# Bias products in four row groups of the array, and earlier transposes, in a mixture-of-experts layer

**Trace summary.** How to read it: one execution, slowest core, us unless ns; L and a number is a source line. 1 busy time by engine, 2 the same in 40 slices (tenths; PEclk the granted TensorE clock), 3 DMA queues, 4 the chain that set the end, 5 groups by cost and what they waited for, 6 DMA issues and landing times.

```text
span 324.3 us, 4126 instructions
## 1 busy us (share of the span) xinstructions
PE 289.7 (89%) x1448; PEld 188.4 (58%) x1448; DVE 124.6 (38%) x354; ACT 82.3 (25%) x150; POOL 73.1 (23%) x74
## 2 busy tenths in 40 slices
PE   3998989999999999999999998999999999999000
PEld 3887967778877778788877743333334444333000
DVE  1494434665403334565414443145231111110085
ACT  3526355554311132243211221100111111111000
POOL 0034230000000000036132224460344555522100
PEclk9999999999999999999999999965999999999855
DMA  7970000000000000081199439398599999941398
GB/s 276 355 261 0 2 0 1 3 0 0 0 34 32 34 32 0 3 345 46 55 369 389 181 87 372 85 331 333 187 333 335 396 419 415 373 185 49 115 393 318
DMA packets 17317, 57.91 MB, mean 179 GB/s; under 512 B 4288, under 2 KB 5952, under 8 KB 13072
## 3 DMA queue, kind: packets, MB, share of 16 engines
q1 hardware_dynamic: 11664, 46.75, 38.1%
q0 software_dynamic: 4192, 8.43, 7.5%
q10 hardware_dynamic: 1440, 2.46, 2.0%
HBM read 51.04 MB, written 10.85 MB: 191 GB/s over the span
## 4 chain that ended last, share of the span: by engine, by line
PE 86%; DMA 6%; DVE 4%; ACT 1%; SPq 1%; issue 1%; POOLq 0%; DVEq 0%; ACTq 0%
PE bank L1142 26%; PE bank L1048 25%; PE bank L1179 13%; PE bank L970 5%; PE bank L1115 4%; DMA parts<-r_tab 4%; PE bank L1092 3%; PE bank L1056 3%; PE bank L1077 2%; PE bank L980 2%; PE bank L1063 1%; DMA xp<-in_xp 1%; SPq L455 1%; DVE tern L698 1%; DVE xT L843 1%
## 5 line engine op out<-in xcount | busy, mean ns | idle before, releaser
L1142 PE MATMUL bank<-wbuf,xT 128*64 128x512 f32 (+2 forms) x352 | 85.8, 608 | 3.0 <-DVE xT L843 3.0
L1142 PEld LDWEIGHTS bank<-wbuf,xT 128*64 128x64 f32 (+2 forms) x352 | 27.4, 142 | 44.0 <-issue 40.1
L469 POOL DMA_INDIRECT slots<-kept,sid x16 | 15.9, 994 | 124.2 <-DVE sid L810 121.2
L843 DVE COPY xT<-bank 128x512 f32<-128x512 f32 x23 | 15.9, 692 | 63.2 <-PE bank L1115 56.9
L648 ACT ACTIVATE res<-bank,recs 128x512 f32<-128x512 f32 x23 | 15.8, 687 | 91.5 <-PE bank L1142 91.5
L1179 PE MATMUL bank<-md,hhi 128*128 128x512 f32 x88 | 38.3, 436 | 0.0
L1048 PE MATMUL bank<-y0hi,mg 128*128 128x512 f32 x88 | 36.1, 410 | 1.1 <-issue 1.1
L484 POOL DMA_INDIRECT r_tab<-res,recs x23 | 23.3, 1015 | 51.1 <-ACT res L648 49.8
L1179 PE MATMUL bank<-md,hlo 128*128 128x512 f32 x88 | 34.5, 392 | 0.0
L1048 PE MATMUL bank<-y0lo,mg 128*128 128x512 f32 x88 | 34.4, 391 | 0.0
L1048 PE MATMUL bank<-y0hi,mu 128*128 128x512 f32 x88 | 34.2, 389 | 0.0
(11 more groups left out here) (163 smaller groups left out, 304.9 us busy)
## 6 DMA issues: line engine op xcount, KB each, us to landing
wbuf<-in_w SPq DMA_DIRECT2D x32, 1024.0 KB, 7.4
parts<-r_tab SPq DMA_DIRECT2D x8, 512.0 KB, 6.9
acc<-in_x SPq DMA_DIRECT2D x1, 2048.0 KB, 14.6
y_tab<-yv SPq DMA_DIRECT2D x8, 256.0 KB, 2.7
out<-acc ACTq DMA_DIRECT2D x8, 256.0 KB, 6.0
base<-in_base SPq DMA_DIRECT2D x3, 352.0 KB, 5.0
xp<-in_xp SPq DMA_DIRECT2D x1, 1040.0 KB, 10.1
slots<-in_pads SPq DMA_DIRECT2D x1, 576.0 KB, 15.7
```

The costliest lines, as they stand in the source:

```text
L469: pool.indirect_dma_start(out=slots, out_offset=bass.IndirectOffsetOnAxis(ap=sid[:, j, k:k + 1], axis=0), in_=rec[:, j, k], in_offset=None ...
L843: nc.vector.tensor_copy(xT[half_][:].rearrange("p c t -> p (c t)"), bank_[:]).then_inc(xt_done, 1)
L1142: v = mm(RS[t % 2][p0:p0 + w], xT[t % 2][:, c, p0:p0 + w], wbuf[buffer(r)][:, c], start=(c == 0), stop=(c == DC - 1))
```

**Starting point.**

| what | value |
|---|---|
| time, median of 3 runs | 325.36 us |
| profiled execution | 326.13 us, span 324.3 us |
| TensorE matmul busy | 289.7 us (89%) |
| VectorE, ScalarE, GpSimd busy | 124.6, 82.3, 73.1 us |
| TensorE on the chain that ended last | 86% of the span |
| bias products' line (L1092) on that chain, from 190 us on | 8.2% |
| granted TensorE clock, 204 to 210 us | 1.00 |
| granted clock, 210 to 216, 216 to 222, 222 to 228 us | 0.74, 0.50, 0.62 |
| granted clock, 228 to 246 us | 1.00 |

**Reference program.**

```python
logits = xf @ gate_w.T
w, idx = jax.lax.top_k(logits, 2)
w = jax.nn.softmax(w, axis=-1)
combine = zeros((T, 32)).at[arange(T)[:, None], idx].add(w)
for W, b, c in zip(expert_w, expert_b, combine.T):
    acc = acc + c[:, None] * (xf @ W.T + b)
x = x + acc
```

**Patch.** The weights of four token tiles (4 x 32 columns) are transposed at once, so that tile q of a half lies on partitions 32q to 32q+31; the bias rows are held four times, once in each group of 32 partitions. The four bias products of a half run from these groups into four banks. The second half's bias products and the later `hist` move behind products of the expert tiles, the copies on VectorE are put in the same order, and the transposes of tiles 0 to 3 move between the pieces of earlier products.

```diff
-        combT = put("combT", [E, NT, P], F32, r_t)
+        combT = put("combT", [P, 2, P], F32, r_t)
-        eb = own("eb", [E, D], F32)
+        eb = own("eb", [P, D], F32)
-        EBB = DN
+        EBB = DN + [BT, BY]
...
             def add_bias(j):
-                dve.wait_ge(eb_mm, j + 1)
-                nc.vector.tensor_tensor(acc[:, j], acc[:, j], EBB[j % 2][:], ALU.add).then_inc(acc2_done, 1)
+                dve.wait_ge(eb_mm, j // TPH + 1)
+                nc.vector.tensor_tensor(acc[:, j], acc[:, j], EBB[j % TPH][:], ALU.add).then_inc(acc2_done, 1)
...
                     if j == NT - 1:
+                        xt_evac(0, 0, XT[1])
                         choose(j - 1)
-                        xt_evac(0, 0, XT[1])
...
+            xt_evac(1, 1, XT[1])
             choose(NT - 1)
-            xt_evac(1, 1, XT[1])
...
-            for j in range(NT):
-                add_bias(j)
-            for t in range(FIRST, FIRST + 2):
-                xt_evac(t, t % 2, XT[t % 2])
+            for half in range(2):
+                for j in range(TPH):
+                    add_bias(TPH * half + j)
+                for t in range(FIRST + 2 * half, FIRST + 2 * half + 2):
+                    xt_evac(t, t % 2, XT[t % 2])
...
-            def bias(j):
-                if j >= 2:
-                    pe.wait_ge(acc2_done, j - 1)
-                mm(EBB[j % 2][:], combT[:, j], eb[:], start=True, stop=True).then_inc(eb_mm, 1)
+            def bias(half):
+
+                if half == 1:
+                    pe.wait_ge(acc2_done, TPH)
+                for q in range(TPH):
+                    rows_ = slice(E * q, E * (q + 1))
+                    v = mm(EBB[q][:], combT[rows_, half], eb[rows_], start=True, stop=True)
+                v.then_inc(eb_mm, 1)
...
-                for t in range(TPH):
-                    v = nc.tensor.transpose(COMBT[half][0:E, P * t:P * (t + 1)], comb[:, TPH * half + t], ident)
-                v.then_inc(combt_mm, 1)
+                nc.tensor.transpose(COMBT[half][:, 0:P], comb[:, TPH * half:TPH * (half + 1)].rearrange("p t e -> p (t e)"),
+                                    ident).then_inc(combt_mm, 1)
...
-                    steps[HC - 1] = (transposes, 0)
+                    steps[HC - 5] = (transposes, 0)
...
             product(0, 1, 2)
+            transposes(1)
             yt(NT - 1)
             product(0, 2, 3)
             logits(NT - 1)
-            product(0, 3, 4)
-            transposes(1)
+            product(0, 3, DC)
+            product(1, 0, 1)
             positions(NT - 1)
-            product(1, 0, DC)
+            product(1, 1, 2)
+            transposes(2)
+            product(1, 2, DC)
             weights_across(1)
-            transposes(2)
-            product(2, 0, DC)
+            product(2, 0, 2)
             transposes(3)
+            product(2, 2, DC)
             product(3, 0, DC)
             pe.wait_ge(eb_in, 16)
             pe.wait_ge(combt_done, 2)
-            for j in range(NT):
-                bias(j)
+            bias(0)
             transposes(FIRST)
-            hist(BY[0:E, 0:E], E, NT, cnt_mm)
             transposes(FIRST + 1)
             product(FIRST, 0, DC)
+            bias(1)
             transposes(FIRST + 2)
             product(FIRST + 1, 0, DC)
             transposes(FIRST + 3)
+            pe.wait_ge(acc2_done, NT)
+            hist(BY[0:E, 0:E], E, NT, cnt_mm)
+            product(FIRST + 2, 0, DC)
...
-    out["eb"] = i["L1_ffn_expert_b"]
+    out["eb"] = np.tile(i["L1_ffn_expert_b"], (TPH, 1))
```

More of the change, by code:

```diff
@@ L607, in combt_evac @@
                     act.wait_ge(hlo_done, 2 * HC)
-                nc.scalar.activation(combT[:, TPH * half:TPH * (half + 1)].rearrange("e j t -> e (j t)"),
-                                     COMBT[half][0:E, :], ACT.Copy).then_inc(combt_done, 1)
+                nc.scalar.activation(combT[:, half], COMBT[half][:, 0:P], ACT.Copy).then_inc(combt_done, 1)
             def weight_tanh(j):
@@ L917, in _ @@
             nc.vector.engine_nop().then_inc(more_done, 1)
-            for t in range(FIRST + 2, FIRST + 4):
+            for t in range(FIRST + 4, FIRST + 6):
                 xt_evac(t, t % 2, XT[t % 2])
@@ L926, in _ @@
             nc.vector.engine_nop().then_inc(before_done, 1)
-            xt_evac(FIRST + 4, FIRST % 2, XT[FIRST % 2])
+            xt_evac(FIRST + 6, FIRST % 2, XT[FIRST % 2])
             dve.wait_ge(list_mm, 1)
@@ L945, in _ @@
             nc.vector.engine_nop().then_inc(todo_done, 1)
-            for t in range(FIRST + 5, TS):
+            for t in range(FIRST + 7, TS):
                 xt_evac(t, t % 2, XT[t % 2])
@@ L1229, in _ @@
             transposes(FIRST + 3)
+            pe.wait_ge(acc2_done, NT)
+            hist(BY[0:E, 0:E], E, NT, cnt_mm)
+            product(FIRST + 2, 0, DC)
+            transposes(FIRST + 4)
+            product(FIRST + 3, 0, DC)
+            transposes(FIRST + 5)
             pe.wait_ge(more_done, 1)
             mm(BY[0:E, 4 * E:4 * E + 1], cf[0:E, C_TRI:C_TRI + E], more[:], start=True, stop=True).then_inc(incl_mm, 1)
-            product(FIRST + 2, 0, DC)
-            transposes(FIRST + 4)
+            product(FIRST + 4, 0, DC)
+            transposes(FIRST + 6)
             pe.wait_ge(before_done, 1)
@@ L1238, in _ @@
             v.then_inc(list_mm, 1)
-            product(FIRST + 3, 0, DC)
-            for t in range(FIRST + 5, TS):
+            product(FIRST + 5, 0, DC)
+            for t in range(FIRST + 7, TS):
                 transposes(t)
```

**Estimate beforehand.** Bound: TensorE's chain between down projection and expert stage, then the gathers. Tile 4's product 10.4 us earlier, less about 1 us second-half bias and about 1 us gather waits, gives about 8.4 us: 317.0 us, range 314.2 to 320.8.

**Effect.** Change in run time: -3.4%.

The kernel after takes 314.63 us (median of 4 runs, 312.47 to 315.92) against 325.28 us (4 runs): ratio 0.9663, 95% interval 0.9607 to 0.972, so 10.65 us faster. The profiled execution was the slowest of the four, 315.92 us with a span of 314.0 us; before, 326.13 us and 324.3 us.

What follows compares the result with a forecast made beforehand.

Steps and rivals of the forecast that it cites:

- its sum: Tile 4's product 10.4 us earlier, less about 1 us second-half bias and about 1 us gather waits: about 8.4 us.
- The overlap of the row groups: Bias products on TensorE: four row groups side by side need about 1 us per half, 2 in all, against 10.95.
- The early transposes: TensorE, tiles 0 to 3: three exposed copies with their issue and one before the first product go, about 3 us.
- The gathers as the new bound: Before tile 4's product: TensorE ready at about 207 us, but gathers start on GpSimd only at 206.62 and 207.98.
- The landing time: Gathers of tiles 4 and 5: from a lone scattered transfer of 2.65 us, expected at about 210.3 and by about 212.
- The prediction's rival: Gathers land 9.6 to 10.2 us after issue, tile 5 at 218: only about 4 us left, 321 us; no chance given.
- 1 us of waits for the gathers behind that of tile 5: After tile 4's product: following gathers share queues with four expert loads, taking about 1 us from the gain.
- the records by which the rows are gathered: Ahead of the gathers on GpSimd: the change does not bring them forward, so tile 4's gather starts only at 206.62.
- eight transposes of the weights becoming two: On TensorE, with the bias products: eight small transposes become two, about 0.9 us.
- The way to slower: TensorE waits 10 us for gathers, then four low-clock products, 1.8 us more each: about 328 us; chance of slower 0.03.

**Why the prediction was right, and where its sum was off.**

**The main cause.** The kernel went from 325.28 to 314.63 us, and the larger part of this is TensorE's granted clock. Before, eight bias products on 32 rows each ran one behind the other for 10.95 us; the granted clock fell from 1.00 to 0.50 (2.4 to 1.2 GHz) during them, and the next product took 5.41 us in place of 3.6. With the same number of products, in the same place, run over all 128 rows, the clock stayed at 1.00, they took 7.70 us, the next product 3.65 us, and the kernel 318.57 us against 325.52: 6.95 us, of which about 0.4 us is fewer transposes. So holding the clock is worth about 6.5 us. The bias part of the change alone, with its row groups and its moved second half, took 316.77 us, 1.8 us less than that. The products shrank by far more, from 7.70 to about 2.2 us, but TensorE then waited about 2 us, for a gather and for a copy, and the next product took 5.35 us at a lower clock. In both profiles of the kernel after the clock stayed at 1.00 through this stage.

**The overlap of the row groups** was predicted at about 1 us for a half and measured at 1.07. With all four products of a half in one row group the kernel took 319.82 us, 5.2 us more than with four groups: 2.55 us in the second half (3.62 against 1.07 us at the same clock), the rest in the first half and in the clock, which fell during it (0.60 and 0.55 in the windows from 208 to 216 us). The Trainium skill, page "TensorE: Matmul & The Clock Gate", section "Why this matters for your kernels", gives 3.07 times for four tiles of 32 rows and 512 columns; the trace agrees roughly, with 3.4 times (3.62 / 1.07). The same section of the Trainium skill says that one product on 32 rows takes the time of one on 128. Here that held as long as the clock did: at 1.00 eight instructions on 32 rows took 3.62 us, and half of the sixteen on 128 rows is 3.85; with the clock falling, sixteen on 32 rows took 10.95 us.

**The early transposes** were predicted to take about 3 us of exposed copies off the chain. Alone they gave 2.87 us (322.65 against 325.52 us). The bias part alone gave 8.75 us (316.77 us). The two sum to 11.6 us, the whole change gave 10.65. A difference of 1 us is within the spread of these kernels' runs (314.96 to 318.33 us for the bias part alone); it would fit a stage that now waits for the gathers.

**The gathers as the new bound** were predicted, and are there: TensorE waits 1.15 and 0.90 us for the gathers of tiles 4 and 5. Without any bias product the kernel took 313.69 us, by the medians 0.97 us less than with them, and TensorE waited 3.26 us in place of 2.05: the first half's products fill time in which TensorE would wait anyway. The landing time was taken from a lone scatter (2.65 us), against the 9.6 to 10.2 us that the view of the gathers' tile gave before. The transposes of tile 4 began 3.4 us after its gather started (207.97 to 211.35), the forecast had 3.7, so the lone transfer was the right row. The prediction's rival, that the gathers land as late as that view has it, failed because the view holds no landing of the gathers in question, only of later ones.

**Where the sum was off.** It gave 8.4 us where 10.65 were measured; 314.63 us lies in the range, near its low end, and the fastest runs, 312.47 and 312.96 us, lie below it. Three terms were mis-sized. First, the sum compared the starts of tile 4's product, 222.91 and an estimated 212.5 us, and did not add that this product itself gets back 5.41 - 3.58 = 1.83 us where the clock holds. Second, it allowed 1 us of waits for the gathers behind that of tile 5; in the profile TensorE has none. Third, it held that the change does not bring forward the records by which the rows are gathered. The gather of tile 4 started at 206.62 us before, at 204.66 us with the change less its bias products and at 204.07 us with the change in one row group, two profiles without the slow start described below: 2 us and more earlier. Most of that seems to come with the early transposes: with the rest of the change in place and these alone back in their old places it started at 206.26 us. They let VectorE write the last token slot, from which the records follow, 1.75 us earlier (the kernel before, then the change in one row group):

```profile
196.75 0.17 DVE L810 CAST sid<-small 128x2 int32<-128x2 f32 x1
```

```profile
195.00 0.17 DVE L809 CAST sid<-small 128x2 int32<-128x2 f32 x1
```

Part of it, about 0.6 us, is the copy of tile 1 (0.69 us on VectorE), which no longer stands between choosing the last tokens' experts and placing them. Single profiles differ by up to about 1 us here: with the bias products on 128 rows, and the transposes as before, the gather started at 205.37 us. With the three terms put right the sum would be about 13.2 us (8.4 + 1.83 + 1 + 2, an estimate), and the fastest run of the kernel after does gain 12.8 (325.28 - 312.47). That the median came out nearer to the forecast is in part luck: the next point took some 2 us of the gain away again, and nothing in the prediction stands for it. A smaller slip did not reach the sum: eight transposes of the weights becoming two was put at 0.9 us, and their rows fell from 0.60 and 0.61 to 0.27 and 0.33 us, so 0.6 at most.

**What took some of it away.** In the two profiles of the kernel after, the first matmuls, which the change does not touch, ran at half pace until about 20 us in place of 12 (four of them in 3.77 us in place of 1.98), and the first expert product started at 189.13 and 188.93 us; it was 185.95 and 185.63 us in the profiles of its two variants with the early transposes and without the slow start. That is some 3 us, and those runs, 315.92 and 317.21 us, are the slowest of their kernel. It is not the larger load of bias rows: the kernel before with the early transposes alone, which loads them as before, had it too. The fastest runs of the kernel after, 312.47 and 312.96 us, are likely free of it, and those between, at 314.4 to 314.9 us, have a lower mean clock (0.961 to 0.962 against 0.968) and likely a fall of the clock behind the wait for the gathers, as the profiles of the bias part alone and of the kernel without bias products show; both are inferred from times and clocks, as no profile caught them in this kernel.

**The way to slower** that the prediction named, late gathers and then four products at the low clock, happened in its first part only: a short wait, and in some variants one slow product (5.35 us with the bias part alone). The expert loads did not bind: from the start of tile 5's product to the end it is 95.25 us, before 95.39.

**What to carry to other kernels.**

Price a run of products on a few rows twice: by its own length, and by what the lower clock costs it and the instruction behind it; to test it, run the same products over all rows and change nothing else. When such a block shrinks, look for what it had been covering (here the gathers, issued as the block began), and read how long such a transfer takes when little else runs; a median over all transfers can hide them (here 9.1 us, where the shortest took 3.2), and a view may lack the very ones that matter. Here products on 32 rows went side by side with operands in four partition groups and outputs in four banks, but once a gather ended the wait, taking them away altogether brought about 1 us (313.69 against 314.66 us).

**What was unexpected of the hardware.**

- The granted clock fell while TensorE was busy without a gap, on instructions of 32 rows: 1.00 up to 210 us, 0.50 from 216 us on, with the bias products from 209.54 us. On 128 rows, same count and columns, it stayed at 1.00.
- It also fell behind waits of TensorE: 0.60 in the window from 214 to 218 us with the bias part alone (waits of 0.30 and 1.69 us), 0.69 from 208 to 212 us without bias products (2.15 and 1.11 us). In the two profiles of the kernel after it did not, with waits of 1.15 and 0.90 and of 1.81 and 1.03 us. The length of the waits alone does not separate these cases; what does stays open.
- In three of the eight profiles the half pace of the first matmuls lasts until about 20 us in place of 12 (3.77 us against 1.98 for the same four matmuls), while the view of the granted clock reads 1.00 from the start in all. The durations tell it, the clock's column does not. What decides how long it lasts stays open.
